# A graph-attention kernel with layer norm: five groups of tiles in place of three, entity products and the score row moved ahead

**Profile.** The page is one execution under the profiler, slowest core; times in us unless marked ns, Lnnn a source line. Parts: engine busy times, 40 slices in busy tenths (PEclk is TensorE's granted clock), DMA queues, the critical chain, the costliest instruction groups (busy, mean ns, idle before and its releaser), DMA issues.

```text
span 72.2 us, 767 instructions; the slowest of 8 cores (69.1 to 72.2 us)
## 1 busy us (share of the span) xinstructions
PE 60.5 (84%) x197; PEld 20.7 (29%) x197; DVE 50.6 (70%) x125; ACT 38.5 (53%) x82; POOL 21.0 (29%) x28
## 2 busy tenths in 40 slices
PE   3999983799986999999999999999999999972000
PEld 1252402233014323332244533431234322302000
DVE  3007988987000899997999992199999999407970
ACT  0600000480006057789979902988999798820830
POOL 4030790000000005651643460006666666000000
PEclk9999999955555558999999999999999999999955
DMA  0689999999999999996000000000000000000002
GB/s 0 137 193 215 181 182 147 154 161 167 182 198 170 172 184 143 172 172 127 14 9 0 0 0 0 0 5 0 0 0 0 0 0 0 0 0 0 0 0 73
DMA packets 2035, 5.70 MB, mean 79 GB/s; under 512 B 304, under 2 KB 688, under 8 KB 1904
## 3 DMA queue, kind: packets, MB, share of 16 engines
q0 software_dynamic: 1008, 4.19, 35.2%
q1 hardware_dynamic: 944, 1.34, 8.3%
q10 hardware_dynamic: 80, 0.13, 0.8%
HBM read 9.73 MB, written 0.13 MB: 137 GB/s over the span
## 4 chain that ended last, share of the span: by engine, by line
PE 61%; DVE 14%; DMA 10%; ACT 6%; issue 3%; SPq 2%; DVEq 0%; ACTq 0%
PE numer L645 34%; PE absent L600 13%; DMA ent<-ent_rows 10%; PE turned L559 5%; PE s1p L665 3%; ACT prob L517 2%; ACT thermo L465 2%; DVE s L295 2%; DVE ent_wa L290 2%; SPq L248 1%; PE lev L612 1%; PE numer L554 1%; ACT reached L471 1%; DVE z L334 1%; DVE m_row L315 1%
## 5 line engine op out<-in xcount | busy, mean ns | idle before, releaser
L645 PE MATMUL numer<-prob,ent 128*65 128x512 f32 x64 | 30.0, 599 | 0.2
L272 POOL TENSOR_TENSOR m_wall<-m_row,wall 128x512 bf16<-128x512 bf16 x14 | 16.2, 1156 | 34.4 <-DVE m_wall L323 34.4
L517 ACT ACTIVATE prob<-z,s_bias 128x512 f32<-128x512 f32 x32 | 22.2, 716 | 5.2 <-DVE z L334 5.1
L334 DVE SCALAR_TENSOR_TENSOR z<-s1p,s_kink,m_wall 128x512 f32<-128x512 f32 x32 | 22.6, 742 | 0.2
L465 ACT ACTIVATE thermo<-steps_row,s_next 128x128 bf16<-128x128 bf16 x20 | 6.9, 389 | 10.5 <-DVE s_next L375 10.5
L645 PEld LDWEIGHTS numer<-prob,ent 128*65 128x65 f32 x64 | 7.9, 136 | 14.9 <-ACT prob L517 8.9
L600 PE MATMUL absent<-wall,thermo 128*128 128x512 bf16 x32 | 10.3, 459 | 0.0
L315 DVE SCALAR_TENSOR_TENSOR m_row<-low_row,low_width,top 128x512 bf16<-128x512 f32 x3 | 2.2, 748 | 9.2 <-ACT low_row L478 9.2
L559 PE MATMUL turned<-ent,ones 128*128 128x512 f32 x8 | 7.4, 1079 | 0.0
L323 DVE TENSOR_TENSOR m_wall<-m_row,wall 128x512 bf16<-128x512 bf16 (+1 forms) x16 | 7.2, 450 | 0.1
L471 ACT ACTIVATE reached<-absent,reach_col 128x512 bf16<-128x512 f32 x3 | 2.1, 687 | 9.1 <-PE absent L600 9.1
(11 more groups left out here) (84 smaller groups left out, 39.3 us busy)
## 6 DMA issues: line engine op xcount, KB each, us to landing
adj<-adj_t POOLq DMA_DIRECT2D x6, 512.0 KB, 13.6
adj<-adj_t POOLq DMA_DIRECT2D x1, 1024.0 KB, 20.4
ent<-ent_rows SPq DMA_DIRECT2D x2, 325.0 KB, 6.1
ent<-ent_rows SPq DMA_DIRECT2D x1, 260.0 KB, 4.4
ent<-ent_rows SPq DMA_DIRECT2D x1, 130.0 KB, 7.1
xt<-x_t ACTq DMA_DIRECT2D x1, 128.0 KB, 4.2
xr<-x_rows SPq DMA_DIRECT2D x1, 128.0 KB, 9.1
out<-y_out SPq DMA_DIRECT2D x1, 128.0 KB, 1.7
```

The lines of the kernel that those rows point to most:

```text
L272: nc.gpsimd.tensor_tensor(m_wall[:, t % YR, :], m_row[:, GROUP_OF[t] % 2, :], tile_of(wall, t), ALU.add).then_inc(m_wall_by_pool, 1)
L334: nc.vector.scalar_tensor_tensor(out=z[:, t % ZR, :], in0=s1p[:, :], scalar=s2_kink[:, t:t + 1], in1=m_wall[:, t % YR, :], op0=ALU.max, op ...
L517: nc.scalar.activation(prob[:, t, :], z[:, t % ZR, :], ACT.Exp, bias=s2_bias[:, t:t + 1]).then_inc(prob_made, 1)
L645: mm = nc.tensor.matmul(numer[g % 2][0:FE, :], ent[:, t, :], prob[:, t, :], start=t == START[g], stop=t == START[g + 1] - 1)
```

**Starting point.**

| what | value |
|---|---|
| time, median of 3 | 74.17 us (73.99 to 74.44) |
| profiled execution | 74.19 us, of which the slowest core's span is 72.2 us |
| spans of the 8 cores | 69.1 to 72.2 us |
| busy over the span | PE 60.5, DVE 50.6, ACT 38.5, POOL 21.0 us |
| chain that ended last | PE 61%, DVE 14%, DMA 10%, ACT 6%, issue 3% |
| ACT, one pass: reached, low_row, numer_sb | 687, 578, 560 ns |
| DVE, one pass: m_row, z | 748, 742 ns |
| PE, one matmul of top at full clock | 0.22 us |

**Task.**

```
scores = (x @ W @ a1)[:, None] + (ent @ W @ a2)[None, :]
e = where(scores > 0, scores, 0.2 * scores)
e = where(adj > 0, e, -9e15)
h = softmax(e, axis=1) @ ent + x
out = layernorm(x + elu(h))            # x 4096x64, ent 4096x64, adj 4096x4096 of 0 and 1
```

**Modification.** The 32 tiles are in groups of 4, 4, 8, 8, 8 in place of 8, 8, 16, with new tables of slots. The entity products 2 and 3 (the sums of all entities) move from behind the first level_row to ahead of the spread of the score range; the s1p product moves from between the two counts of the first group to directly behind top. Group 1 is counted, and its level row made, ahead of the first tile. Only tile 0 is still made as a pair by VectorE, and one more tile's m_wall goes to GpSimd. One batch of two warming matmuls falls away (14 to 13 in all, now behind count_all(0) and count_levels(0)). add_even moves to behind the last tile.

```diff
--- before.py
+++ after.py
@@ -18,31 +18,31 @@
 SPARE = 1.01
 WHOLE = 1.5 * 2.0 ** 23
 
-GROUPS = (8, 8, 16)
+GROUPS = (4, 4, 8, 8, 8)
 LOADS = (4, 4, 4, 4, 8, 4, 4)
 PIECES = (8, 10, 10, 4)
 WALL_SLOT = (-1, -1, 0, 2, 8, 10, 12)
-LEVEL_SLOT = (0, 4, 14)
-COLS_SLOT = (0, 7, 16)
-REACH_SLOT = (-1, 0, 10)
+COUNT_SLOT = (-1, -1, 1, 3, 8, 10, 12)
+LEVEL_SLOT = (-1, -1, 4, 10, 18)
+COLS_SLOT = (-1, 3, 7, 17, 24)
+REACH_SLOT = (-1, -1, 0, 7, 11)
 LEVELS_BY_DVE = (0, 1, 2, 3, 12, 13, 14, 15, 16, 17, 18, 19)
 EARLY_BY_DVE = 4
 LEVELS_BY_ACT = (4, 5, 6, 7, 8, 9, 10, 11, 20, 21, 22, 23, 24, 25, 26, 27, 28, 29, 30, 31)
 EARLY_BY_ACT = 8
-LEVELS_SLOT = (0, 1, 2, 3, 4, 5, 5, 6, 7, 8, 9, 9)
-REACHED_SLOT = (-1, 3, 12)
-LOW_SLOT = (-1, 4, 13)
-RESCALE_SLOT = (-1, 7, 16)
-COPY_SLOT = (10, 18)
-TURN_SLOT = (13, 21)
-SCALE_SLOT = (-1, 14, 26)
-TAKE_SLOT = (-1, 24)
-BARE_SLOT = 18
-EVEN_SLOT = 20
-LAST_SLOT = 28
+LEVELS_SLOT = (0, 1, 2, 3, 4, 5, 6, 6, 7, 8, 8, 9)
+REACHED_SLOT = (-1, -1, 3, 10, 16)
+LOW_SLOT = (-1, 0, 4, 11, 18)
+RESCALE_SLOT = (-1, 2, 9, 17, 24)
+COPY_SLOT = (6, 14, 20, 28)
+TURN_SLOT = (8, 15, 22, 28)
+SCALE_SLOT = (-1, 11, 19, 26, 31)
+TAKE_SLOT = (-1, 18, 24, 30)
+BARE_SLOT = 22
+EVEN_SLOT = 24
 ENT_SLOT = 4
 LAG = 1
-WARM = (5, 3, 2, 2, 2)
+WARM = (5, 3, 2, 3)
 
 
 def gat_layernorm(nc, adj_t, x_t, x_rows, ent_rows, w_a, out):
@@ -71,15 +71,11 @@
     ZR = 6
     YR = 12
     BY_DVE = [0] + list(range(2, TILES, 2))
-    LATE = START[G - 1]
-    PAIRED = (0, LATE)
+    PAIRED = (0,)
     BY_POOL = [t for t in range(3, TILES, 2) if t - 1 not in PAIRED]
     HALF = LEVELS // 2
     REACH_AT = 2 * F
     LEVEL_AT = REACH_AT + G
-
-    def count_slot(v):
-        return WALL_SLOT[v] + 1
 
     with ExitStack() as ctx:
         def sb(name, shape, dt):
@@ -388,6 +384,7 @@
             for t in LEVELS_BY_DVE[EARLY_BY_DVE:]:
                 lay_levels(t)
             build_walls(1)
+            total_reach(1)
             dve.wait_ge(low_width_made, 1)
             dve.wait_ge(s2_kink_made, 1)
             dve.wait_ge(s1p_mm, 1)
@@ -399,7 +396,7 @@
                 for v in range(NL):
                     if WALL_SLOT[v] == t:
                         build_walls(v)
-                        if v in LAST_LOAD[1:]:
+                        if v in LAST_LOAD[2:]:
                             total_reach(LAST_LOAD.index(v))
                 if t == ENT_SLOT:
                     add_entities()
@@ -407,18 +404,14 @@
                     find_bare()
                 if t in TAKE_SLOT:
                     take_sums(TAKE_SLOT.index(t))
-                if t == LAST_SLOT:
-                    add_even()
-                if t + 2 == LATE:
-                    make_z(t + 1)
                 if t + 2 in START[1:G]:
                     make_max(START.index(t + 2))
                 if t + 2 < TILES:
                     add_walls(t + 2)
-                if t + 2 != LATE:
-                    make_z(t + 1)
+                make_z(t + 1)
                 if t + 2 < TILES:
                     make_z(t + 2)
+            add_even()
             for n, bank in enumerate((turned, lev)):
                 part = slice(n * CH // 2, (n + 1) * CH // 2)
                 dve.wait_ge(last_turned, n + 1)
@@ -511,6 +504,7 @@
                 lay_levels(t)
             find_reached(0)
             make_low(0)
+            find_reached(1)
             act.wait_ge(s2_bias_made, 1)
             for t in range(TILES):
                 act.wait_ge(z_made, t + 1)
@@ -565,15 +559,15 @@
             nc.tensor.matmul(aux[:, F:2 * F], wa[:, F + 1:F + 2].to_broadcast([F, P]), wa[:, 0:F], start=True, stop=True)
             nc.tensor.matmul(aux[0:F, 0:2], wa[:, 0:F], wa[:, F:F + 2], start=True, stop=True).then_inc(wa_mm, 1)
             warm(WARM[1])
-            add_entities(0)
-            add_entities(1)
-            warm(WARM[2])
+            for n in range(NE):
+                add_entities(n)
             pe.wait_ge(end_made, 1)
             pe.wait_ge(ident_bf_made, 1)
             nc.tensor.matmul(lev[:, 0:P], end[:, 0:1].to_broadcast([P, P]), ident_bf[:, :], start=True, stop=True).then_inc(end_spread, 1)
             pe.wait_ge(wa_col_made, 1)
             pe.wait_ge(xt_loaded, 16)
             nc.tensor.matmul(top[:, :], wa_col[:, 0:1].to_broadcast([F, P]), xt[:, :], start=True, stop=False, skip_group_check=True)
+            nc.tensor.matmul(s1p[:, :], wa_col[:, 0:1].to_broadcast([F, P]), xt[:, :], start=True, stop=True).then_inc(s1p_mm, 1)
 
             def wait_levels(n):
                 if n in LEVELS_BY_DVE:
@@ -660,21 +654,21 @@
                 mm.then_inc(sums_turned, 1)
 
             count_all(0)
+            warm(WARM[2])
+            count_levels(0)
             warm(WARM[3])
-            count_levels(0)
-            nc.tensor.matmul(s1p[:, :], wa_col[:, 0:1].to_broadcast([F, P]), xt[:, :], start=True, stop=True).then_inc(s1p_mm, 1)
+            level_row(0)
+            count_all(1)
             count_levels(1)
-            level_row(0)
-            add_entities(2)
-            add_entities(3)
+            level_row(1)
             for t in range(TILES + LAG):
                 for g in range(1, G):
                     if t == COLS_SLOT[g]:
                         max_columns(g)
                 for v in range(NL):
-                    if count_slot(v) == t and WALL_SLOT[v] >= 0:
+                    if COUNT_SLOT[v] == t:
                         count_levels(v)
-                for g in range(1, G):
+                for g in range(2, G):
                     if t == REACH_SLOT[g]:
                         count_all(g)
                     if t == LEVEL_SLOT[g]:
```

**Predicted.** A serial chain ahead of the tiles, then TensorE, VectorE and ScalarE near their limits, bound the kernel. Minus 4, minus 1.5, plus 2 for clock and tail, plus about 1.8 of ScalarE work: 1.7 us less, 72.5 us (70.9 to 74.2).

**Effect.** Change in run time: -2.9%.

The change takes the median from 74.29 us to 71.95 us (4 runs each; 71.63 to 72.08 after), a ratio of 0.9705 with a 95% interval of 0.9655 to 0.9755. The profiled execution took 71.88 us; its slowest core has a span of 70.1 us, and the eight spans lie between 69.3 and 70.1 us where before they lay between 69.1 and 72.2 us.

What follows compares the result with a forecast made beforehand.

Steps and rivals of the forecast that it cites:

- the front: Serial chain ahead of the tiles: a first group of 4 tiles brings the first exponential near 22.1 us, 4 us earlier.
- the late bound: Gap from 44 to 50 us, VectorE busy 3.27 of 6.00 us, bound of the 16-tile group late: up to 1.5 us gained.
- s1p leaving the chain: Between the first group's counts ahead of the tiles: the s1p product, 2.07 us, leaves the serial chain.
- The first sums at the lower clock: TensorE at 0.50 up to 27 us: group 2's counts come late and ScalarE waits about 1.5 us.
- the 0.5 us for the end: At the end: scaling behind the last exponential and the late turn of group 3 cost about 0.5 us.
- The cost of two more groups: ScalarE: near 3 us per added group, 5.5 to 6 in all, making it the limit; about 1.8 us finds no gap.
- the clock and the tail: Plus 2 us in the sum: ScalarE's wait of about 1.5 us at the lower clock and about 0.5 at the end.
- The rival: Early slots: ScalarE's blocking waits meet slow counts, VectorE stalls, all the added 6 us is seen: 74.8 us; slower, chance 0.14.

**Why the prediction was right, and where its steps missed.**

The prediction said 72.5 us (70.9 to 74.2), faster with a chance of 0.77. Measured were 71.95 us against 74.29. The direction and the size held, by a sum whose two main terms were off in opposite directions: on the slowest cores the front gave 5.7 us where 4 were forecast, and the loop took 3.6 us where the forecast comes to about 1.8 with its wait for the clock (the 1.5 and 1.8 us of added cost less the 1.5 us of the late bound). That the total came within 0.6 us of the measured time is in part luck, and the main cause of the gain, the clock, was not in it.

**The main cause is TensorE's granted clock.** The kernel before left TensorE idle for 1.6 to 2.6 us ahead of the matmul that spreads the score range (the spread, below). In or behind that first gap the clock fell from 2.4 to 1.2 GHz on all eight cores, on six of them for 13.6 us, until 25.6 to 27.8 us. The change moves two entity products into that gap (0.73 us of it are left on the core profiled), and the counts and the level row of the second group, with three warming matmuls, fill the waits that follow. The clock then stays at 1.00 on five cores and falls for 3.4 us on three. Four kernels form a square, each as a ratio to the kernel before on its own chip: the new order alone 0.998 (73.85 over 74.03, medians without an interval; the clock falls later, on seven of eight cores at a second gap, of 3.29 to 3.69 us, where two entity products had stood); the five groups alone 1.036 (76.66 over 74.03, medians without an interval; the clock falls as before, on four cores for 10 us or more); order and five groups 0.9705 (0.9655 to 0.9755); and the order with the old three groups and twelve warming matmuls in the second gap 0.9668 (0.9598 to 0.9739). The last has none of the new groups and gives the whole gain. What the fast two share, and the slow two lack, is that both gaps are filled: 15 of their 16 profiled cores stayed at 1.00 or fell for 3.4 us only, and one, in the kernel with three groups, fell for 10.2 us. Six more warming matmuls in the first gap of the kernel before, and nothing else, left two of eight cores at full clock and five with a fall of 3.4 us, against none and one before; over all executions on that chip the cores with a mean clock of 0.90 or less went from 36 of 56 to 4 of 32. The core that still fell for 10.2 us set the time of the profiled one, and the ratio (0.9751, 0.9402 to 1.01) settles nothing by itself.

The length of the gap does not say how long the clock stays down. On the core of the kernel before with the longest gap, 2.61 us, it came back after 3.4 us; on the one with the shortest, 1.60 us, after 13.6 us. Nor is a short gap a guard: with 0.73 us of idle time ahead of the spread it fell on two cores of the kernel after, and not on two others. What decides this between cores is open.

By parts, between the start of the spread and that of the first exponential: 13.97 us with three groups at the lower clock, 10.99 us with three groups at full clock, 8.27 us with five groups at full clock. So 2.98 us come from the clock and 2.72 us from the smaller first group. The loop (from the first exponential to the last copy of the sums) takes 38.0 us with three groups at full clock and 40.8 to 42.2 us with five. The groups by themselves therefore cost 0.1 to 1.5 us net, and 1.3 on the slowest core of the profiled run (42.03 less 38.01, less 2.72), while the clock gives 2.98 there, and 0.46 more since the loop of the slowest core before lay that much above 38.01 (its clock was low up to 27.8 us, 1.7 us into the loop). The sum, 2.1 us, is the difference of the two slowest spans, 72.2 and 70.1.

The two cannot be added freely. With five groups and the clock low up to about 26 us the loop took 43.9 to 44.4 us, against 41.1 us on the cores of the same kernel that were back at full clock by 18 us. That was seen with the five groups in the old order, where the last entity products stand right ahead of the first sums, so it is the price of a slow clock together with that order.

The Trainium skill, in "TensorE: Matmul & The Clock Gate", section "What's actually happening", describes the lower clock as the default that activity releases. By that rule the filled gaps are the gain, and the runs agree in direction: 0.50 for 13.6 us on six of eight cores behind gaps of 1.6 to 2.2 us, and 1.00, or 0.50 for 3.4 us only, on 15 of 16 cores where the gaps were filled.

**The front.** The prediction had the first exponential 4 us earlier, at 22.1 us. It came 5.73 us earlier, at 20.31. The step that failed is the one on the clock: it took the lower clock as given until 27 us (0.50 in the window from 24 to 27 us), and priced the first group's counts and level row at half speed. It read PEclk as a state of that stretch of time and did not ask what TensorE had done before it fell, although the timeline before shows the gap of 1.60 us ahead of the spread, and the change puts work into it. Of the 5.7 us that the front gave, 2.98 are the clock.

**s1p leaving the chain.** The prediction counted its 2.07 us as a gain. Between cores with three groups at full clock it is none: with s1p moved the first exponential came 10.98 us behind the spread, with s1p in its old place 10.99 us. With s1p out of the way the second count waits 1.29 us for its wall, and with s1p (1.12 us) ahead of it 0.26 us. At the lower clock its worth was not measured.

**The first sums at the lower clock.** The prediction charged 1.5 us of waiting for them. They ran at full clock and the charge fell away. So did the 0.5 us for the end: the tail took 7.7 us before and after.

**The late bound of the last group.** Right as a reading: VectorE's idle time from 44 to 50 us is gone (5.96 of 6.00 us busy). A gain does not show: TensorE had been busy 5.79 of those 6.00 us already, and three groups and five at the same clock show the loop longer by 3.3 us with five. What the bound is worth by itself was not isolated.

**The cost of two more groups.** The prediction put 5.5 to 6 us on ScalarE, of which 1.8 would be seen beyond the late bound's gain of 1.5; that is a loop longer by about 0.3 us, and 2 us more for the clock and the tail. Measured: 3.3 us. One row each of the loop, the first of the kernel after on core 0, the second of the kernel before with six more warming matmuls on core 4, both at full clock throughout (window, length, busy us and count of PE, PEld, DVE, ACT, POOL, then PEclk):

```profile
20.34:61.70 41.36, 38.98 (x163) 13.59 (x165) 34.60 (x65) 35.27 (x80) 17.32 (x15) 1.00 0.33 56
```

```profile
22.37:60.38 38.01, 37.07 (x138) 12.52 (x138) 32.59 (x60) 30.57 (x65) 16.18 (x14) 1.00 0.30 50
```

ScalarE is busy 4.7 us more (35.27 against 30.57) and still idle for 6 us. TensorE is busy 1.9 us more (38.98 against 37.07) and idle 1.4 us more (2.38 against 0.94), which makes the 3.3 us. The idle time lies in good part near the start, 1.5 of the 2.4 us ahead of 28 us: the waits of the whole loop of the kernel after, on its slowest core (engine and line waiting, for whom, us, times, longest), show the early groups' walls and bounds behind the waits for the exponentials:

```profile
PEld numer L639 <- ACT prob L511: 6.7, 12, 1.1
...
PEld lev L628 <- DVE m_row L311: 2.2, 1, 2.2
PEld absent L594 <- DVE wall L299: 1.9, 2, 1.2
...
DVE acc L347 <- PE turned L653: 2.4, 2, 1.3
...
DVE wall L299 <- DMA adj<-adj_t: 1.1, 1, 1.1
```

Of the 3.3 us, 0.5 is the wait for an adjacency load: with half of the adjacency transfers left out the loop took 40.83 to 40.87 us on every core, 2.8 us above the 38.01 of three groups. One pass of 128x260 in place of four of 128x65 for each scaling took 2.5 us from ScalarE and shortened the loop by 0.8 us. So most of the cost is not ScalarE's. By the busy times TensorE is the first limit of the loop, which takes 1.19 us a tile with three groups (38.01 over 32; TensorE is busy 1.16 of it, VectorE 1.02 and ScalarE 0.96), and not the 0.9 us that the prediction read; no run took work from TensorE in the loop to show it. The step that failed is the naming of ScalarE as the limit. How the rest of the idle time divides among the bounds, the walls and the exponentials was not isolated.

**The rival.** Slower by early stalls at the lower clock, 74.8 us: that is what the five groups did without the new order, 76.66 us. The mechanism was real in part: on a core at 0.50 up to 26 us ScalarE's rescale waited 5.0 us in all for TensorE, against 2.2 us on one back at full clock by 18 us, and the first sums, for which an exponential was ready at 22.34 us, started at 27.46 us behind entity products at half speed, which the rival did not name. With the new order, and the clock that came with it, the first sums started 1.5 us behind the first exponential.

**What to carry to other kernels.**

Where TensorE's granted clock falls, look at the idle time that comes before the fall, and price a change that fills it with everything behind at full clock as one of the outcomes; a filler of dummy matmuls tests that in one line. A move that closes one gap can open another: look at where the moved work had stood. On eight cores a long fall on one of them is enough to set the time, so look at all of them and not at the slowest alone. And a wait on the chain of waits is no measure of what its removal gives: 15.01 us of a load stood on the chain, and halving the loads shortened the loop by 0.5 us on the middle core and the time by nothing.

**What the runs showed of the hardware.**

A pass of 512 bf16 columns takes 0.43 us at the lower clock and 0.216 us at the higher, as the chain of waits of the kernel before shows for the same operation (start us, us, what, count):

```profile
15.94 1.71 PE absent L600 x4
...
37.24 1.73 PE absent L600 x8
```

The Trainium skill, in "TensorE: Matmul & The Clock Gate", section "Wait — 56ns, not 53.3ns?", gives 426.7 and 215.7 ns for this width at the two clocks; the trace agrees.

PEclk reads 1.00 at the start of the record although TensorE is slow there. On core 6 of the kernel before, the four passes of the first two entity products and the windows around them:

```profile
5.84 3.78 PE L559 MATMUL turned<-ent,ones 128*128 128x512 f32 x4
```

```profile
6.00:8.00 2.00, 2.00 (x3) 1.00 0.96 176
```

The same four passes take 1.88 us at full clock (at 19.30 us on core 4 of the kernel with six more warming matmuls). Ahead of the first change of the clock that the record holds, the speed is to be read from the durations.

Which cores fall is not fixed. The kernel before had spans from 69.1 to 72.2 us over its cores in one execution, and they follow the clock: 0.945 on the shortest, 0.870 to 0.881 on six of the others, which lie at 71.1 to 72.2 us. One thing does not fit: in its 14 executions beside the experiments, 65 of 112 cores had a mean clock of 0.885 or less, but ten had 0.967 to 0.973 and spans of 70.7 to 72.8 us all the same. They have no trace, and what slowed them is open. The start of the spread, which the arrival of the entity rows sets, varied from 11.13 to 12.31 us over the cores of the kernel after, and on another chip up to 13.21 us.
